# Eight-stage transformer kernel: three window batches in flight, and requests, dummy matmuls and splits moved in six stages

## The chip, the cores and the metric

One core of one Trainium2 chip runs the whole program in one launch. The metric is the device time of a run in microseconds. The kernel before took 1695.46 us, the median of 3 runs (1694.0 to 1697.7).

## The reference, cut to what matters

x has 8 batches of 56 rows and 256 columns; the context has 8 batches of 1500 rows and 256 columns. Four layers follow one another, each an attention and a feed-forward part with a residual sum:

```
x = x + L0_xattn(layernorm(x), ctx, itok, ...)   # window attention: 16 heads, 9 context rows around an index
x = x + L0_ffn(layernorm(x), W1, W2)             # lookup feed-forward
x = x + L1_xattn(layernorm(x), ctx, mask)        # memory attention, one head over 1500 rows
x = x + L1_ffn(...)                              # mixture of experts
x = x + L2_xattn(layernorm(x), ctx, ctx, ...)    # linear attention: feature sums of the context
x = x + L2_ffn(...)                              # quantised feed-forward
x = x + L3_xattn(layernorm(x), ctx, Wq, Wk, Wv, Wo)  # full attention, 16 heads of 128
x = x + L3_ffn(...)                              # mixture of experts
```

In L0 the queries and keys are low-rank: q_lat = x W_dq (96 columns), keys and values come from a 64-column latent of the gathered context rows plus a rotary part of 64 columns. In L3 each head's scores are folded to x (Wq Wk^T) ctx^T, and its output is (attn ctx) Wv Wo.

## The kernel before, in words

Each stage is one block: all engines meet at its end, and the next stage's first instructions come after that. Inside a block the engines run their own lists and wait on semaphores. The order is setup (line 198), window attention (271), lookup feed-forward (716), memory attention with the feature sums of linear attention (820), mixture of experts (2230), linear attention (1283), quantised feed-forward (1494), full attention (1715), mixture of experts again, store. x stays in on-chip memory, two batches to a tile of 128 partitions (x_rows). Each stage begins with a layer norm: VectorE's statistics (142 to 156), GpSimd's power for the reciprocal root (161), TensorE's transposes (169) and ScalarE's copies to xn_cols (176).

**Setup** clears x_rows, loads x on SP's and ScalarE's queues and ident on SP's, and ends when all have landed.

**Window attention.** SP requests six index tables, then the key weights, w_dq, w_uq_t, w_uk_t, w_qr, rope_q, and last w_uv_t and w_o. TensorE makes the rotary key weights (398), turns the normalised rows (169), projects down to q_lat (404), multiplies w_uq_t by w_uk_t head by head into w_abs (409, "absorb"), and makes eight pairs of heads' queries (420, 422), which VectorE rotates (630 to 636) into q_cat. The value and output weights are multiplied (431) to w_vo. Then comes a loop over the 8 batches. A batch's context rows are gathered by GpSimd (376, four indirect DMAs), turned on TensorE (444, `turn_rows`, 12 transposes into PSUM banks 0 to 2), copied by ScalarE (557) and VectorE (647), projected (452, 455, `project`, 4 + 4 matmuls), finished as keys by ScalarE (562) and VectorE (653, 656, 657), turned to values (463, `turn_keys`, bank 4) and copied (566), multiplied with the queries that GpSimd staged (386; 473, `score`, 16 matmuls), scaled and masked with a row maximum by VectorE (663, 668), exponentiated by ScalarE (575, eight with sums), normalised by VectorE (673, 675), turned (483, `turn_probs`, 8 transposes), copied (582), mixed with the values (495, `mix`, 16 matmuls) and stored to lat (681). The loop is rolled, two batches to a turn, and at batch b TensorE does

```
turn_rows(b + 1); project(b + 1); turn_probs(b); turn_keys(b + 1); score(b + 1); mix(b)
```

so two batches are in work. `scores` and `neg_max` have one buffer. After the loop the output projection (522, 64 matmuls) reads all of lat.

**Lookup feed-forward.** SP requests its two weight matrices (f_w1, f_w2: 1 MB each) at the stage's start; the first matmul is line 757.

**Memory stage.** SP requests the context transposed (ctx_t) of batch 0, the weights and masks, ctx_t of batch 1, then byte masks, ctx_r and more. The scores of a pair of batches (950) need both ctx_t, the staged queries (924), and the keys behind them (988) need the split weights (1103 on ScalarE, 1166 on VectorE). TensorE's list of this stage is straight-line code over the 8 batches.

**Linear and quantised stages.** Linear attention begins with the norm and query projections (1324). The quantised stage turns weights (1554, 1563), then the quantised x (1570), projects up (1581, 64 matmuls), waits for VectorE's hidden values of all four row pairs, and then goes pair by pair through transposes (1593) and the down projection (1600).

**Full attention.** For 16 heads a folded weight is made: weights arrive eight heads in a set (a_w, 1787), are split into a high and a low fp32r part (1999 ScalarE, 2096 VectorE) and multiplied. SP then requests context rows (a_raw, 1797), split by ScalarE at 1993. The tail multiplies per head the mixed rows by Wv in fp32 (1955, `value`, 4 matmuls), splits the result (2083, 2211) and multiplies by Wo in split parts (1964, `output`, 12 matmuls of 256 columns).

## Time and profile before

The profiled execution took 1700.07 us; the trace's span is 1698.3 us, with a mean granted TensorE clock of 0.946 of full speed. Engines' busy time over the span: TensorE 1507.7 us (89%), its weight loads 1279.2, VectorE 1021.0 (60%), ScalarE 706.4 (42%), GpSimd 201.1 (12%); DMA moved 108 MB.

| stage | from to, us | TensorE busy | VectorE | ScalarE | GpSimd | clock |
|---|---|---|---|---|---|---|
| setup | 0 to 6.7 | 0 | 0.92 | 0 | 0.19 | 1.00 |
| window attention | 6.7 to 193.8 | 137.22 | 93.62 | 63.48 | 46.07 | 0.95 |
| lookup | 193.8 to 234.6 | 30.87 | 19.59 | 6.97 | 1.05 | 0.87 |
| memory stage | 234.6 to 600 | 334.52 | 282.99 | 174.34 | 119.69 | 0.96 |
| mixture of experts | 600 to 736.5 | 124.89 | 91.60 | 61.65 | 1.05 | 0.94 |
| linear | 736.5 to 776 | 28.36 | 13.64 | 8.30 | 1.01 | 0.79 |
| quantised | 776 to 837 | 41.18 | 35.90 | 17.34 | 1.74 | 0.72 |
| full attention | 837 to 1530 | 659.05 | 373.74 | 298.37 | 29.29 | 0.97 |
| mixture of experts, store | 1530 to 1698 | 151.61 | 109.01 | 75.96 | 1.01 | 0.94 |

The busy times are sums of instructions of one engine in the stretch. A stage's length less TensorE's busy time is the time in which TensorE waited; the clock says how fast it was while it worked. Names of engines in the rows: PE is TensorE, DVE VectorE, ACT ScalarE, POOL GpSimd, SP SyncE; L444 is line 444.

### The profile page before, as it was taken

To read this page: it belongs to the slowest core of one execution; us is meant where nothing else is said; L and a number is where in the kernel's file an instruction comes from. 1 tells how busy PE (TensorE), PEld (TensorE's weight loads), DVE (VectorE), ACT (ScalarE), POOL (GpSimd) and SP (SyncE) were. 2 spreads that over 40 slices of the span, in tenths; PEclk is the share of its full clock that TensorE was granted. 3 is DMA by queue.
4 is the path that set the end of the run, shared out by engine and by line. 5 is a ranking of instruction groups with operands and counts; after the bars stand their busy time and mean duration, and the time that the engine had idled before them with its cause. 6 is when DMAs were issued, how large, how long until landed. Compare 5 with 4: busy or idle time off the path is not lost. (4 is left out here: it accounts for less than half of the span.)

```text
span 1698.3 us, 29077 instructions
## 1 busy us (share of the span) xinstructions
PE 1507.7 (89%) x11161; PEld 1279.2 (75%) x11161; DVE 1021.0 (60%) x1500; ACT 706.4 (42%) x1259; POOL 201.1 (12%) x210
## 2 busy tenths in 40 slices
PE   5776769999988979977478999999999999997998
PEld 3454548788867869956367999999998988776997
DVE  4654346777888866635566555655555555336665
ACT  1344115454544444523134444544544444224543
POOL 3231003000069800000000000000000000000000
PEclk9999779999998979987589999999999999998999
DMA  5110134212110033200131010111101120023331
GB/s 170 37 55 19 50 129 135 113 52 106 65 82 2 2 113 108 86 26 1 62 104 43 37 37 37 38 62 47 37 37 47 63 62 1 1 74 120 113 115 54
DMA packets 27777, 107.99 MB, mean 64 GB/s; under 512 B 5670, under 2 KB 7846, under 8 KB 23142
## 3 DMA queue, kind: packets, MB, share of 16 engines
q1 hardware_dynamic: 24486, 98.24, 17.2%
q0 software_dynamic: 2624, 7.77, 1.6%
q8 instruction: 78, 1.28, 0.3%
q10 hardware_dynamic: 560, 0.46, 0.1%
q14 instruction: 29, 0.24, 0.0%
HBM read 106.00 MB, written 0.46 MB: 63 GB/s over the span
## 5 line engine op out<-in xcount | busy, mean ns | idle before, releaser
L1903 PE MATMUL psum<-a_r_hi,a_p_store 125*128 125x256 f32 x1344 | 259.3, 278 | 1.4 <-issue 0.7
L1903 PEld LDWEIGHTS psum<-a_r_hi,a_p_store 125*128 125x128 f32 x1344 | 215.6, 188 | 7.9 <-issue 0.9
L2053 ACT CAST a_p_store<-psum 125x512 fp32r<-125x512 f32 x168 | 98.6, 587 | 284.8 <-PE psum L1919 284.7
L2179 DVE TENSOR_TENSOR a_p_store<-psum,a_p_store 125x512 fp32r<-125x512 f32 x168 | 116.2, 691 | 158.0 <-ACT a_p_store L2053 158.0
L1903 PE MATMUL psum<-a_r_lo,a_p_store 125*128 125x256 f32 x672 | 186.1, 277 | 0.0
L1123 ACT ACTIVATE c_feat<-psum 125x512 f32<-125x512 f32 x192 | 99.2, 603 | 93.1 <-PE psum L1020 90.9
L1256 DVE SCALAR_TENSOR_TENSOR c_w_all<-c_feat,c_mask_now,c_w_all 125x1024 f32<-125x1024 f32 x88 | 119.3, 1355 | 25.8 <-ACT c_feat L1123 22.3
L1880 PE MATMUL psum<-a_t_hi,a_q_hi 128*128 128x500 f32 x336 | 131.2, 446 | 3.0 <-issue 3.0
L1903 PEld LDWEIGHTS psum<-a_r_lo,a_p_store 125*128 125x128 f32 x672 | 126.6, 188 | 6.2
L2157 DVE TENSOR_REDUCE a_neg_max<-psum 128x1 f32<-128x1500 f32 x56 | 96.4, 1721 | 32.6 <-DVE a_inv L2171 19.5
L1880 PE MATMUL psum<-a_t_lo,a_q_hi 128*128 128x500 f32 x336 | 104.3, 392 | 0.0
L1880 PE MATMUL psum<-a_t_hi,a_q_lo 128*128 128x500 f32 x336 | 104.1, 391 | 0.0
L1919 PE MATMUL psum<-ident,a_prob 128*125 128x128 f32 x672 | 101.5, 273 | 2.2 <-DVE a_p_store L2179 1.9
L2328 PE MATMUL psum<-m_x_hi,m_w_hi 128*128 128x448 f32 x256 | 95.8, 374 | 2.1 <-DVE m_prod L2447 1.8
L2328 PE MATMUL psum<-m_x_lo,m_w_hi 128*128 128x448 f32 x256 | 95.2, 372 | 0.0
L2328 PE MATMUL psum<-m_x_hi,m_w_lo 128*128 128x448 f32 x256 | 95.0, 371 | 0.0
L1830 POOL COPY a_q_tile<-a_q_all 128x256 f32 x56 | 28.2, 506 | 550.4 <-DVE a_q_lo L2151 487.2
L1919 PEld LDWEIGHTS psum<-ident,a_prob 128*125 128x125 f32 x672 | 87.7, 186 | 3.9 <-issue 3.8
L2036 ACT ACTIVATE a_prob<-psum,a_neg_max 128x1500 f32<-128x1500 f32 x56 | 85.3, 1523 | 10.8 <-DVE a_neg_max L2157 10.8
L2447 DVE TENSOR_TENSOR m_prod<-m_gate_silu,psum 128x448 f32<-128x448 f32 x64 | 39.7, 621 | 74.5 <-ACT m_gate_silu L2400 74.4
L2343 PE MATMUL psum<-m_w_hi,m_hid_hi 128*128 128x256 f32 x256 | 73.7, 288 | 7.8 <-DVE m_hid_lo L2503 7.8
L1880 PEld LDWEIGHTS psum<-a_t_hi,a_q_lo 128*128 128x128 f32 x336 | 63.7, 189 | 13.3
(340 smaller groups left out, 3552.3 us busy)
## 6 DMA issues: line engine op xcount, KB each, us to landing
m_w<-in_m_pack SPq DMA_DIRECT2D x64, 448.0 KB, 3.3
c_ctx_t<-in_ctx_t SPq DMA_DIRECT2D x8, 1500.0 KB, 6.9
c_ctx_r<-in_ctx_r SPq DMA_DIRECT2D x8, 1500.0 KB
a_raw<-in_ctx_t SPq DMA_DIRECT2D x8, 1500.0 KB
a_raw<-in_ctx_r SPq DMA_DIRECT2D x8, 1500.0 KB
a_w<-in_a_w SPq DMA_DIRECT2D x32, 256.0 KB, 2.7
w_o<-in_w_o SPq DMA_DIRECT2D x1, 2048.0 KB, 17.8
f_w<-in_f_w SPq DMA_DIRECT2D x2, 1024.0 KB, 5.9
```

The costliest lines, as they stand in the source:

```text
L1123: act.activation(feat[:, u % 2, x, h, :], ps[0:KP, bank_of(u, 2 * x + h), :], ACT.Relu) \
L1256: dve.scalar_tensor_tensor(feat_sum[:, :, :], feat[:, u % 2, x, :, :], mask_now[:, t + x:t + x + 1], feat_sum[:, :, :], ALU.mult, ALU.add) ...
L1880: ins = pe.matmul(ps[:, 3 * (x % 2) + k, 0:KN], q[:, x % 2, c, :], t[:, b, c, k * KN:(k + 1) * KN], start=(m == 0), stop=(m == len(product ...
L1903: ins = pe.matmul(ps[:, 7, 0:D], p[:, t, :], v[:, t, :], start=(t == 0 and m == 0), stop=(t == KT - 1 and m == 2))
L1919: ins = pe.transpose(ps[0:KP, 6, y * P:(y + 1) * P], prob[:, x % 2, t * KP:(t + 1) * KP], core.ident[:, :])
L2036: act.activation(prob[:, x % 2, :].rearrange("p (k n) -> p k n", k=3), ps[:, 3 * (x % 2):3 * (x % 2) + 3, 0:KN], ACT.Exp, bias=neg_max[:, ...
L2053: act.copy(p_hi[:, 4 * u:4 * u + 4, :].rearrange("p t n -> p (t n)"), ps[0:KP, 6, :]).then_inc(p_hi_ready, 1)
L2157: dve.tensor_reduce(neg_max[:, x % 2:x % 2 + 1], ps[:, 3 * (x % 2):3 * (x % 2) + 3, 0:KN], AXIS.XY, ALU.max, negate=True).then_inc(maxed, 1)
L2179: dve.tensor_tensor(p_lo[:, p4, :].rearrange("p t n -> p (t n)"), ps[0:KP, 6, :], p_hi[:, p4, :].rearrange("p t n -> p (t n)").bitcast(F32 ...
L2328: ins = pe.matmul(packed(ps[:, 2 + 2 * k + s % 2, 0:TOK]), wt[:, s, at], tok(xt, c), start=(c == 0 and m == 0), stop=(c == DC - 1 and m == 2))
L2343: ins = pe.matmul(ps[:, t // 2, (t % 2) * D:(t % 2 + 1) * D], h[:, s % 2, t * P:(t + 1) * P], wt[:, s, 4 * P:4 * P + D], start=(first and ...
L2447: dve.tensor_tensor(prod[:, s % 2, :], gate_silu[:, s % 2, :], ps[:, 4 + s % 2, 0:TOK], ALU.mult).then_inc(product, 1)
```

## The change

It has six parts.

1. Setup is gone as a block. Its clears, x and ident move into window attention's block. SP now requests ident, x, w_kvc_t, w_kr2, w_dq, w_kvc, w_qr, rope_q, then the index tables, w_uv_t, w_o; ScalarE's queue requests half of x, w_uq_t and w_uk_t. Absorb stands before the down projection, and lat is cleared first on VectorE instead of after the queries.
2. The window loop is written out for the 8 batches, three of them in work; `scores` and `neg_max` have two buffers, the values are turned in bank 2, the two halves of w_vo and the output projection (banks 3 and 4) are placed between the batches.
3. In the lookup stage SP requests what the memory stage's SP requested first (both ctx_t, weights, masks), behind f_w1 and f_w2. The buffers are opened before the lookup stage.
4. `keep_busy` puts dummy bf16 matmuls of 128 x 512 on TensorE: 8 at the end of the first mixture of experts, 11 at the start and 8 at the end of linear, 24, 22 and 8 in quantised, 22 and 10 at the start of full attention.
5. In full attention SP requests all sets of folding weights before context rows 0, and in the tail the next set of weights waits for its low part to be made rather than for the output matmuls.
6. `value` in the tail becomes six fp32r matmuls of split parts instead of four fp32; ScalarE and VectorE make the split parts of Wv (512 columns with Wo's instead of 256) and of the mixed rows (896 columns); its loop is written out for 16 heads.

```diff
+    def load_memory_inputs(self, sp):
+        sp.dma_start(self.ctx_t[:, 0, :, :], dram["ctx_t"][0]).then_inc(self.memory_t_in[0], DMA)
...
+        sp.dma_start(self.ctx_t[:, 1, :, :], dram["ctx_t"][1]).then_inc(self.memory_t_in[1], DMA)
+    def keep_busy(self, pe, n, bank=5):
+        for _ in range(n):
+            pe.matmul(self.psum[:, bank, :], self.idle[:, 0:P], self.idle[:, :], start=True, stop=True)
...
@@ window_attention, TensorE
             core.ln_tensor(pe, k_ln)
+            pe.wait_ge(absorb_in, DMA * 2)
+            for h in range(H):
+                ins = pe.matmul(ps[0:QC, 3 + h // 8, (h % 8) * KVC:(h % 8 + 1) * KVC],
+                                w_uq_t[:, h, :], w_uk_t[:, h, :], start=True, stop=True)
+            ins.then_inc(comp_mm, 1)
             pe.wait_ge(core.ln_cols, core.cols_ready(k_ln))
+            pe.wait_ge(down_in, DMA)
...
+            value_output(0)
+            pe.wait_ge(q_rot, 2 * HH)
+            pe.wait_ge(q_abs, 1 + 2 * HH)
+            turn_rows(0)
+            project(0)
+            value_output(1)
+            turn_rows(1)
+            pe.wait_ge(comp_ready, 5)
+            score(0)
+            project(1)
+            turn_keys(0)
+            turn_rows(2)
+            for b in range(B):
+                score(b + 1)
+                project(b + 2)
+                turn_keys(b + 1)
+                if b >= B - 2:
+                    output(b - (B - 2))
+                if b == B - 1:
+                    output(2)
+                turn_probs(b)
+                turn_rows(b + 3)
+                mix(b)
+            output(3)
...
@@ window_attention, ScalarE
+            for b in range(B):
                 exps(b)
+                latent_keys(b + 2)
+                values(b + 1)
                 turned_probs(b)
+                turned_rows(b + 3)
@@ window_attention, VectorE
+            dve.memset(core.x_rows[:, :, :], 0.0).then_inc(zeroed, 1)
+            dve.memset(core.minus_half[:, :], -0.5).then_inc(halves, 1)
+            link(dve.memset(core.idle[:, :], 0.0))
+            link(dve.memset(lat[:, :, :], 0.0))
+            dve.wait_ge(x_loaded, DMA * B)
...
+            for b in range(B):
+                scored(b + 1)
                 normalise(b)
+                rotary_keys(b + 2)
+                turned_table(b + 3)
                 mixed(b)
@@ lookup_ffn
             sp.dma_start(w2[:, :, :], dram["f_w2"]).then_inc(w_in, DMA)
+            core.load_memory_inputs(sp)
@@ quantised_ffn, TensorE
+            core.keep_busy(pe, 24, bank=0)
             for i in range(PAIRS):
                 pe.wait_ge(x_quant, i + 1)
...
             pe.wait_ge(hid_ready, PAIRS)
+            core.keep_busy(pe, 22)
@@ full_attention, SP
-            next_weights(1)
+            with sp.Fori(1, turns) as i:
+                next_weights(i)
             context_rows(0)
-            with sp.Fori(2, turns) as i:
-                next_weights(i)
...
-                    sp.wait_ge(out_mm, Z + (i - 1) * WS + s + 1)
+                    sp.wait_ge(w_lo_ready, Z + H + (i - 1) * WS + s + 1)
@@ full_attention, TensorE
+            core.keep_busy(pe, 22)
             core.ln_tensor(pe, k_ln)
+            core.keep_busy(pe, 10)
...
                 for c in range(DC):
-                    ins = pe.matmul(packed(ps[:, 2 + s % 2, 0:TOK]), w[:, s, c * P:(c + 1) * P],
-                                    q_all[:, c, :, bass.ds(n * S, S)], start=(c == 0), stop=(c == DC - 1))
+                    for m, (wt, x) in enumerate(split(w_parts, mixed_parts)):
+                        ins = pe.matmul(ps[:, 2 + s % 2, 0:TOK], wt[:, s, c * P:(c + 1) * P], x[:, s % 2, c, :],
+                                        start=(c == 0 and m == 0), stop=(c == DC - 1 and m == 2))
@@ full_attention, ScalarE (VectorE makes the low parts in the same order)
+            def split_outputs(n):
...
+                act.copy(w_hi[:, s, :], w[:, s, :]).then_inc(w_hi_ready, 1)
+                act.wait_ge(mix_kept, Z + B * RT)
+                act.wait_ge(v_mm, Z + n - 1)
+                act.copy(mixed_hi[:, s % 2, :, :].rearrange("p c (b q) -> p c b q", b=B),
+                         q_all[:, :, :, n * S:(n + 1) * S]).then_inc(mixed_hi_ready, 1)
```

## Rows read from the trace of the kernel before

**Rows 1.** Window loop: stretch, length, busy PE, PEld, DVE, ACT, POOL; clock, DMA share, GB/s.

```profile
58.00:163.00 105.00, 77.56 (x471) 51.10 (x468) 54.77 (x67) 45.36 (x159) 31.77 (x31) 0.95 0.16 45
```

**Rows 2.** Timeline of the front: start, length, engine, line, operation, idle before.

```profile
7.19 1.54 DVE L142 BATCH_NORM_STATS2 bn<-x_rows 128x6 f32<-128x256 f32 x4 [5.26 <-PEq L203]
...
17.67 3.73 PE L404 MATMUL psum<-xn_cols,w_dq 128*96 128x512 f32 x4 [1.16 <-ACT xn_cols L176]
22.89 5.38 PE L409 MATMUL psum<-w_uk_t,w_uq_t 128*96 128x64 f32 x32 [1.49 <-DMA rope_q<-in_c_rope_q]
29.47 1.83 PE L420 MATMUL psum<-q_lat,w_abs 96*128 96x448 f32 x2 [1.19 <-ACT w_abs L540]
...
56.94 3.47 DVE L642 MEMSET lat<- 128x4096 f32 x1 [0.92 <-DVE q_cat L636]
```

**Rows 3.** DMA issues of the first 60 us: KB each, median us to landing.

```profile
w_uk_t<-in_w_uk_t SPq DMA_DIRECT2D x1, 512.0 KB, 6.6
```

**Rows 4.** Timeline of TensorE: one batch of the loop, and the last row transposes.

```profile
85.34 1.51 PE L444 MATMUL psum<-ident,got 126*128 126x126 f32 x12
88.27 1.96 PE L452 MATMUL psum<-got_t,w_key 128*128 128x504 f32 x4 [1.43 <-DVE got_t L647]
90.16 1.90 PE L455 MATMUL psum<-got_t,w_key_sw 128*64 128x504 f32 x4
92.54 0.99 PE L483 MATMUL psum<-ident,prob 112*126 112x112 f32 x8 [0.47 <-DVE prob L675]
94.68 0.66 PE L463 MATMUL psum<-ident,keys 128*126 128x128 f32 x4 [1.16 <-DVE keys L657]
95.17 1.89 PE L473 MATMUL psum<-keys,q_now 128*112 128x126 f32 x16
96.99 0.99 PE L495 MATMUL psum<-prob_t,vals 126*64 126x112 f32 x16
...
151.99 1.51 PE L444 MATMUL psum<-ident,got 126*128 126x126 f32 x12
```

**Rows 5.** Timeline of TensorE: the end of the window stage.

```profile
171.01 1.75 PE L483 MATMUL psum<-ident,prob 112*126 112x112 f32 x8 [6.31 <-DVE prob L675]
...
175.95 15.77 PE L522 MATMUL psum<-w_vo,lat 128*128 128x256 f32 x64 [0.72 <-DVE lat L681]
```

**Rows 6.** Line 675 alone: shortest, median, longest ns, first and last start.

```profile
L675 DVE TENSOR_TENSOR prob<-prob,inv x8: 1207/1208/2494, 75.7 to 169.7; 112x1008 f32<-112x1008 f32 x8
```

**Rows 7.** Timeline of the lookup stage: its first matmul.

```profile
201.36 2.58 PE L757 MATMUL psum<-xn_cols,f_w 128*128 128x448 f32 x3 [3.35 <-DMA f_w<-in_f_w]
```

**Rows 8.** Timeline of the memory stage's start.

```profile
240.79 0.40 POOL L924 COPY c_q_pair<-xn_cols 128x256 f32<-128x256 f32 x1 [3.64 <-ACT xn_cols L176]
...
246.95 0.69 DVE L1166 TENSOR_TENSOR c_wf_lo<-c_w_all,c_wf_hi 128x512 fp32r<-128x512 f32 x1
249.09 7.92 PE L950 MATMUL psum<-c_ctx_t,c_q_pair 128*64 128x500 f32 x24 [9.47 <-DMA c_ctx_t<-in_ctx_t]
```

**Rows 9.** Busy time by stretch: linear's start, and two stretches of quantised.

```profile
739.50:746.00 6.50, 4.95 (x12) 3.00 (x13) 1.00 (x4) 1.07 (x2) 0.00 (x0) 0.50 0.39 122
789.50:798.00 8.50, 7.29 (x29) 6.48 (x30) 1.14 (x4) 1.55 (x3) 0.00 (x0) 0.60 0.01 2
813.50:830.50 17.00, 13.89 (x54) 11.38 (x54) 12.31 (x20) 2.71 (x9) 0.00 (x0) 0.50 0.00 0
```

**Rows 10.** Timeline of full attention's start.

```profile
844.99 1.05 POOL L161 TENSOR_TENSOR rstd<-var_eps,minus_half 128x4 f32<-128x4 f32 x1 [36.23 <-issue]
```

**Rows 11.** Timeline of ScalarE in full attention's folds.

```profile
878.60 0.62 ACT L1999 CAST a_t_hi<-a_w 128x512 fp32r<-128x512 f32 x1 [9.63 <-DMA a_w<-in_a_w]
```

**Rows 12.** Busy time by stretch: full attention's tail.

```profile
1478.50:1528.50 50.00, 50.00 (x255) 35.46 (x255) 15.23 (x32) 13.21 (x31) 0.00 (x0) 0.97 0.21 63
```

**Rows 13.** Timeline of TensorE in the tail: two output matmuls, nine apart.

```profile
1489.65 0.28 PE L1964 MATMUL psum<-a_t_hi,a_head_lo 128*128 128x256 f32 x1
...
1490.70 0.28 PE L1964 MATMUL psum<-a_t_hi,a_head_lo 128*128 128x256 f32 x1
```

More of the change, by code:

```diff
@@ L77, in __init__ @@
         self.ident = sb("ident", [P, P])
+        self.idle = sb("idle", [P, 512], BF16)
         self.bn = sb("bn", [P, PAIRS, 6])
@@ L395, in _ @@
                 pe.sem_inc(x, Z)
-            pe.wait_ge(fold_in, DMA * 4)
+            pe.wait_ge(fold_in, DMA * 3)
             for c in range(DC):
@@ L406, in _ @@
             ins.then_inc(q_mm, 1)
-            pe.wait_ge(query_in, DMA * 4)
-            for h in range(H):
-                ins = pe.matmul(ps[0:QC, 3 + h // 8, (h % 8) * KVC:(h % 8 + 1) * KVC],
-                                w_uq_t[:, h, :], w_uk_t[:, h, :], start=True, stop=True)
-            ins.then_inc(comp_mm, 1)
+            pe.wait_ge(query_in, DMA * 2)
             pe.wait_ge(q_abs, 1)
@@ L494, in mix, with output @@
                     for k in range(2):
-                        ins = pe.matmul(ps[k * KVC:(k + 1) * KVC, 7, at], vals[:, s, g, :], prob_t[:, k, at],
+                        ins = pe.matmul(ps[k * KVC:(k + 1) * KVC, 7, at], vals[:, b % 2, g, :], prob_t[:, k, at],
                                         start=True, stop=True)
                 ins.then_inc(lat_mm, 1)
-            def step(i, s, more=True):
-                b, after = 2 * i + s, (i + s, 1 - s)
-                if more:
-                    turn_rows(b + 1, *after)
-                    project(b + 1)
-                turn_probs(b)
-                if more:
-                    turn_keys(b + 1, 1 - s)
-                    score(b + 1, 1 - s)
-                mix(b, s)
-            turn_rows(0, 0, 0)
-            project(0)
-            turn_keys(0, 0)
-            score(0, 0)
-            with hinted_loop(pe, 0, PAIRS - 1) as i:
-                for s in range(2):
-                    step(i, s)
-            for s in range(2):
-                step(PAIRS - 1, s, more=(s == 0))
-            pe.wait_ge(lat_ready, Z + B)
-            pe.wait_ge(comp_ready, 5)
-            for i in range(PAIRS):
+            def output(i):
+                pe.wait_ge(lat_ready, Z + 2 * i + 2)
                 for j in range(HH):
-                    ins = pe.matmul(ps[:, i // 2, (i % 2) * D:(i % 2 + 1) * D], lat[:, j, i * P:(i + 1) * P],
+                    ins = pe.matmul(ps[:, 3 + i // 2, (i % 2) * D:(i % 2 + 1) * D], lat[:, j, i * P:(i + 1) * P],
                                     w_vo[:, j, :], start=(j == 0), stop=(j == HH - 1))
@@ L525, in _ @@
                     ins.then_inc(out_mm, 1)
+            pe.wait_ge(out_in, DMA * 2)
+            value_output(0)
[22 more added lines that the diff above has]
+            output(3)
         @block.scalar
         def _(act):
+            load_rows(act, 0)
+            for dst, src in ((w_uq_t, "w_uq_t"), (w_uk_t, "w_uk_t")):
+                act.dma_start(dst[:, :, :], dram[src]).then_inc(absorb_in, DMA)
             for x in (got_t_ready, key_latent, val_ready, exped, prob_t_ready):
@@ L546, in _, with value_output @@
                              .rearrange("p (n q) -> p n q", q=GQ)).then_inc(q_abs, 1)
-            for a in range(2):
+            def value_output(a):
                 act.wait_ge(comp_mm, 3 + a)
@@ L891, in _ @@
         def _(sp):
-            sp.dma_start(ctx_t[:, 0, :, :], dram["ctx_t"][0]).then_inc(t_in[0], DMA)
-            for dst, src in weights + ((b_k[:, :], "c_b_k"), (mask2[:, :, :], "c_mask2")):
-                sp.dma_start(dst, dram[src]).then_inc(w_in, DMA)
-            sp.dma_start(ctx_t[:, 1, :, :], dram["ctx_t"][1]).then_inc(t_in[1], DMA)
             for k in range(2):
@@ L1969, in output @@
                 ins.then_inc(out_mm, 1)
-            with hinted_loop(pe, 0, turns) as i:
-                for s in range(WS):
-                    value(i * WS + s, i, s)
-                    if s:
-                        output(i * WS + s - 1, s - 1)
-                output(i * WS + WS - 1, WS - 1)
+            for n in range(H):
+                value(n, n % WS)
+                if n:
+                    output(n - 1, (n - 1) % WS)
+            output(H - 1, WS - 1)
         @block.scalar
@@ L2651, in program @@
         core = Core(nc, ctx, dram)
-        setup(core)
         with ExitStack() as early:
             for stage in STAGES_A:
+                if stage is lookup_ffn:
+                    core.open_memory_inputs(early)
                 if stage is memory_attention_and_features:
```

299 lines of the change are left out of this document (163 added, 136 removed).

## The prediction

> **What bounds the kernel now.** I read the page's busy shares first: TensorE is busy for 89% of the span, so only stretches in which it waits or runs at the lower of its two clock levels (1.2 instead of 2.4 GHz) can give time back. The slices of the page show where these are: the first fifth, and a few short dips later. Then I went stage by stage, with the view of busy time by stretch, the timeline and the waits. Six places matter.
>
> The window stage's loop holds 77.56 us of TensorE work in 105 us, while VectorE has 54.77, ScalarE 45.36 and GpSimd 31.77 [rows 1]: no engine is full, so a chain of dependences sets the pace. One batch shows it: seven pieces of TensorE work, and 1.43, 0.47 and 1.16 us of idling for VectorE ahead of three of them [rows 4]. At the loop's end the last batch has nothing beside it: TensorE idles 6.31 us for the normalised probabilities, and the output projection starts at 175.95 and takes 15.77 [rows 5]. Ahead of the loop the first query matmul comes at 29.47 [rows 2]. The memory stage idles 9.47 us for its second context [rows 8]. The linear and quantised stages have stretches at half clock [rows 9], and full attention's tail is the opposite case, TensorE 50.00 of 50.00 us busy [rows 12], so that only less work shortens it.
>
> **The front of the window stage.** Statistics start at 7.19, released by the end of the setup block; the 32 absorb matmuls start at 22.89 after waiting 1.49 us for a DMA and take 5.38, and the first query matmul starts at 29.47 after another 1.19 [rows 2]. The change lets the statistics wait for x alone (estimate 0.5 to 1 us earlier), requests w_uk_t on ScalarE's queue in the beginning (it lands 6.6 us after its issue [rows 3], so at about 11 to 13 instead of some 19), and runs the absorb matmuls before the down projection. TensorE then has, from the turned rows' end (about 13, estimate), 5.38 of absorb and 3.73 of down projection [rows 2] and a copy: the first query matmul at 22 to 23. Gain 6 to 8; I take 7. The clearing of lat, 3.47 us at 56.94 on VectorE [rows 2], moves to its front, where the DMA of x hides it; if x lands sooner than the clear ends, up to 3 of the 7 are lost. The index tables are requested later, beside work that does not read them.
>
> **The loop.** In order of a batch the pieces are 1.51, 1.96, 1.90, 0.99, 0.66, 1.89 and 0.99 [rows 4], sum 9.90 us; one batch takes (151.99 - 85.34)/5 = 13.33. The new order puts score(b+1), project(b+2), turn_keys(b+1) ahead of turn_probs(b), and turn_rows(b+3) ahead of mix(b). Does each find its input? score(b+1) needs keys that VectorE finished during the batch before. project(b+2) needs rows turned a batch before. turn_probs(b) is the tight one: TensorE reaches it 1.89 + 3.86 + 0.66 = 6.4 us after the batch's start, and by then ScalarE must have done eight exponentials and VectorE the scoring of the next batch and the normalising. With ScalarE's 45.36 us over about 7.5 batches (6.0 each) and VectorE's 54.77 (7.3 each) [rows 1] I walk it to about 6.2 us: it just fits, with nothing to spare. turn_rows(b+3) needs a gather begun two batches earlier; GpSimd's 31.77 us over 7 batches are 4.5 each, far below 10. So the pace becomes TensorE's own, about 9.9.
>
> Sum over the stretch: from 58.00 to the end of the output projection at 175.95 + 15.77 = 191.72 are 133.7 us. TensorE's work in it is 77.56 [rows 1], 3.5 for the last batch's two pieces (two of 1.75 each, one of them shown), 15.77 for the output [rows 5], about 97; the new code interleaves the output with the last two batches, whose waits it covers. I add 3 us for filling the pipeline (the first batches' copies and exponentials have nothing in front) and get 100: gain 34. Bounds: 36.7 with no wait at all; and 10 if the pace of 13.33 stays and only the 13 us between 163 and the output are filled. The stage together: 41, from 16 to 45.
>
> A rule speaks against it. Row: the normalising multiplication takes 1208 ns, but once, beside GpSimd's work, 2494 [rows 6]. The Trainium skill, page "SBUF — State Buffer", section "Who interferes with whom", says that a VectorE operation with two SBUF inputs and a GpSimd operation that reads SBUF take a shared port pair by an exclusive lock, so that the later one stands still; the row agrees with that. In the change GpSimd's copies and gathers fall into a batch of 9.9 instead of 13.3 us, and the normalising has no slack. By the row one collision in eight stays (1.3 us in all); if each batch collided it would be 8 x 1.29 = 10 us. I take the row; the other is a rival.
>
> **The lookup and the memory stage.** Now the query block is ready at 240.79 + 0.40, and the score matmuls start at 249.09, released by the second context's DMA [rows 8]. The change puts both contexts and the weights into SP's queue at the lookup stage's start, some 40 us earlier, so the scores start at about 241.3 and end at 249.2. Behind them on TensorE stand the keys, which need the last split weight (246.95 + 0.69 = 247.6 [rows 8]): nothing late next, since ScalarE's split still follows its own column copies at the same time. Gain 7.8 at most; I take 7.7. On SP's queue f_w stays ahead of the contexts. TensorE already waits 3.35 us for it [rows 7]. If transfers of one queue shared the engines evenly instead of going in order, the 2 MB of f_w would move beside 3.8 MB and take up to as long again as now, from 193.8 to 201.36, 7 us: range 0 to 7.8.
>
> **Dummy matmuls.** Linear: in its first 6.5 us TensorE has 4.95 us at half clock [rows 9]; at full it would be 2.5 less, but a DMA wait lies in the middle; gain 0 to 2, I take 1. Quantised, up projection: 7.29 us of work at a granted 0.60 [rows 9]; with half of it lost to the lower level, I take 3. Down projection: there three of four pairs take 17.00 us, 5.67 each, at 0.50; VectorE has 12.31 us in them, 4.1 per pair [rows 9], so at full clock VectorE sets 4.1 and 3 x 1.57 = 4.7 go. The 24 dummies stand in the gap before the x transposes, and I allow 0.2 for a delay of these. Quantised together 7.5, from 3 (the clock falls anyway during VectorE's chains) to 9. Full attention: its first rows are normalised only after GpSimd at 844.99, which had idled 36.23 us, by the profile for nothing [rows 10]; the 22 dummies lie beside this and cost nothing; the first folds at the higher clock: 1, from -1 to 3 as in the neighbouring stages. If GpSimd's pause moves with the code, this moves too.
>
> **SP's order in full attention.** ScalarE waits 9.63 us until 878.60 for folding weights [rows 11], because the context rows move ahead of them. With the weights first that wait goes, and the rows come later, when ScalarE's split of them, standing in its order among the last folds, waits instead. The stall moves by its own length; I take 0, bounds -5 and +5 (half of the wait, either way).
>
> **The tail.** A head takes 50.00/16 = 3.13 us [rows 12]. fp32r matmuls of 256 columns start (1490.70 - 1489.65)/9 = 0.117 us apart [rows 13]; the 12 output matmuls of a head are 1.40, so the four fp32 ones of value() about 1.6. Six of 448 columns in fp32r are 6 x 0.117 x 448/256 = 1.23. The head becomes 2.65; 16 x 0.48 = 7.7. New on ScalarE and VectorE: the columns per head go from 704 (448 + 256) to 1856 (448 + 512 + 896); their 13.21 and 15.23 us over 16 heads [rows 12] become 2.2 and 2.5 per head, just under 2.65. Off go about 2 us for the first head's split, which has no cover, and some for VectorE so near the bound: I take 5, from 0 to 8.
>
> **Sum.** 41 + 7.7 + 1 + 7.5 + 1 + 0 + 5 = 63.2 us. The profiled execution took 1700.07, so 1636.9; the median of the runs is 4.6 lower, 1695.46, and so I predict 1632.
>
> **Rivals.**
> (a) The window loop does not reach TensorE's pace. turn_probs has no slack: each us that exponentials or normalising are later adds 8. Halfway between 9.9 and 13.33 it costs 14: 1646. Collisions like the one of 2494 ns [rows 6] in each batch cost the 10 us reckoned above: 1642. For it: VectorE and ScalarE would be busy 6 to 7.5 us of 9.9 in a long chain. Against it: the straight order gives each piece nearly a batch of distance.
> (b) The dummies do not hold the clock, or delay work, and the tail becomes VectorE's: 1 + 7.5 + 1 + 5 shrink to 3: 1643.
> (c) The moved requests collide: f_w late by as much as the contexts come early, 1640; with SP's order at -5, 1645. Here the change does not do what it says.
> (d) Slower: the code that is no longer a loop has to be fetched, and engines stand still for it. Price: GpSimd's pause before 844.99 [rows 10], of which some 6 us are explained by no dependence (estimate: the stage begins at 837, and its statistics take little over 1 us). It decides from 63/6, some ten such pauses on the path; 16 would give 1632 + 96 = 1728. Against it: the loop of before shows TensorE no pause at its turns [rows 4], and the memory stage's straight-line code keeps TensorE busy for 334.52 of 365.4 us (the table of stages). The Trainium skill, page "Runtime: NRT & Kernel Launch", section "Instruction fetch mechanics", says that fetching goes ahead in sequence and that taken branches break it: by that rule the change would rather save pauses, though the trace shows none here to save.
>
> **How the numbers follow.** The forecast 55%, (a) 22%, (b) 10%, (c) 9%, (d) 4%. With all gains at their upper ends (45 + 7.8 + 2 + 9 + 3 + 5 + 8 = 80) the time is about 1615; (a) with the pace nearly unchanged, 24 us, and some of (b) give 1667. The range is 1612 to 1668. About 0.2%, 3.4 us, is what can be told from no change. Cases that end within it need the losses of (a), (b) and (c) together or a few of (d): 2%. Slower by more: 3%. Faster 95%.
>
> **What would show it.** Starts of the row transposes 9.8 to 10.2 us apart in the middle batches, no idle time ahead of the probability transposes, and TensorE's last window matmul at about 150. If VectorE's normalising ends that wait in each batch, (a) is right. The first query matmul at 22 to 23. Memory scores some 7 us after their stage's start, f_w not later than now. A granted clock of 1.00 in both quantised stretches. In full attention the wait for weights gone and one for context rows of like length in its place. A head of the tail every 2.65 us. The prediction is wrong if the stage ends later than 170, or if "issue" idling appears in the straight code.

## The result, and the profile after

The changed kernel took 1631.07 us, the median of 4 runs (1628.52 to 1631.52), against 1696.58 for the kernel before beside it: a ratio of 0.9615, 95% interval 0.9598 to 0.9632. The prediction was 1632. The profiled execution's span is 1629.2 us, 69.1 less than before.

Where the 69.1 us lie is seen best between marks that both kernels have: the starts of GpSimd's power operation in each stage's norm (line 161 before, 185 after). Each number is the difference of two such starts in one profiled execution.

| from norm to norm | before | after | difference | predicted |
|---|---|---|---|---|
| window attention | 185.15 | 137.13 | -48.0 | -41 |
| lookup | 41.55 | 42.19 | +0.6 | 0 |
| memory stage | 364.49 | 355.12 | -9.4 | -7.7 |
| mixture of experts | 137.45 | 138.67 | +1.2 | 0 |
| linear | 38.72 | 37.73 | -1.0 | -1 |
| quantised | 68.19 | 60.96 | -7.2 | -7.5 |
| full attention | 688.28 | 681.39 | -6.9 | -6 |
| mixture of experts, store | 165.03 | 166.59 | +1.6 | 0 |

The sum is -69.1, predicted -63.2. How much of such a difference is the change has to be read with care: the last stage's code is not changed at all, and over the fourteen profiles of this study that stage took 164.65 to 167.02 us. The first mixture of experts fell into two groups, near 137.3 and near 138.7, each with kernels that have dummies and kernels that have none. A stage's difference of 2 us in one pair of profiles says nothing.

The page after, its busy shares and two lines of its slices (each digit a tenth of a 40th of the span):

```profile
PE 1498.5 (92%) x11301; PEld 1274.7 (78%) x11306; DVE 1043.6 (64%) x1517; ACT 722.2 (44%) x1275; POOL 197.8 (12%) x210
...
PE   6997799999889799887879999999999999888998
...
PEclk9998999999999799999989999999999999998999
```

TensorE's busy time is nearly what it was (1507.7 before), but part of it is now dummy matmuls. Without them the changed kernel is busy for 1475.2 us in a span of 1631.4 (the run without dummies, below). So about half of the gain is time in which TensorE has none of the program's own work, some 156 us instead of 191, and half is work that takes 32 us less.

The timeline of the changed kernel (start, length, engine, line, operation, idle before and its releaser). Lines have moved: 652 is the clear of lat, 166 the statistics, 198 the turning of the normalised rows, 449 the product of value and output weights (w_vo), 464 is `turn_rows`, 509 `turn_probs`, 521 `mix`, 727 the normalising, 400 GpSimd's staging of queries, 802 the lookup's first matmul, 989 the memory scores, 2042 the split of context rows.

```profile
3.60 3.47 DVE L652 MEMSET lat<- 128x4096 f32 x1 [0.92 <-DVE idle L651]
...
7.11 1.54 DVE L166 BATCH_NORM_STATS2 bn<-x_rows 128x6 f32<-128x256 f32 x4
...
13.11 1.22 PE L412 MATMUL psum<-w_kr,w_kvc_t 64*128 64x128 f32 x4 [13.11 <-DMA w_key<-in_w_kvc]
...
14.26 1.97 PE L198 MATMUL psum<-ident,xn_rows 128*128 128x128 f32 x8
...
16.02 5.27 PE L419 MATMUL psum<-w_uk_t,w_uq_t 128*96 128x64 f32 x32
...
24.52 0.99 PE L437 MATMUL psum<-q_lat,w_abs 96*128 96x448 f32 x2 [0.72 <-issue]
...
48.26 1.51 PE L464 MATMUL psum<-ident,got 126*128 126x126 f32 x12 [0.88 <-DVE q_cat L682]
...
54.55 1.89 PE L449 MATMUL psum<-w_o,w_uv_t 128*64 128x256 f32 x14
...
91.48 1.49 PE L464 MATMUL psum<-ident,got 126*128 126x126 f32 x12
...
98.20 0.94 POOL L400 COPY q_now<-q_cat 128x896 f32<-128x896 f32 x1
98.43 1.78 DVE L727 TENSOR_TENSOR prob<-prob,inv 112x1008 f32<-112x1008 f32 x1
100.27 0.99 PE L509 MATMUL psum<-ident,prob 112*126 112x112 f32 x8 [0.35 <-DVE prob L727]
101.09 1.49 PE L464 MATMUL psum<-ident,got 126*128 126x126 f32 x12
102.51 0.99 PE L521 MATMUL psum<-prob_t,vals 126*64 126x112 f32 x16
...
108.03 1.21 DVE L727 TENSOR_TENSOR prob<-prob,inv 112x1008 f32<-112x1008 f32 x1
...
110.13 1.49 PE L464 MATMUL psum<-ident,got 126*128 126x126 f32 x12
...
139.96 3.72 PE L529 MATMUL psum<-w_vo,lat 128*128 128x256 f32 x16 [0.72 <-DVE lat L733]
...
154.06 14.83 PE L802 MATMUL psum<-xn_cols,f_w 128*128 128x448 f32 x32 [4.29 <-DMA f_w<-in_f_w]
...
193.39 0.40 POOL L963 COPY c_q_pair<-xn_cols 128x256 f32<-128x256 f32 x1 [3.64 <-ACT xn_cols L205]
193.84 6.69 PE L989 MATMUL psum<-c_ctx_t,c_q_pair 128*64 128x500 f32 x24 [1.62 <-POOL c_q_pair L963]
...
757.99 1.84 PE L1643 MATMUL psum<-q_wd_cols,q_hid_cols 128*128 128x256 f32 x12 [0.99 <-ACT q_hid_cols L1683]
...
781.22 1.05 POOL L185 TENSOR_TENSOR rstd<-var_eps,minus_half 128x4 f32<-128x4 f32 x1 [29.88 <-issue]
...
830.96 1.04 ACT L2042 CAST a_r_hi<-a_raw 125x1024 fp32r<-125x1024 f32 x1 [9.80 <-DMA a_raw<-in_ctx_r]
```

The reader is to see, from the top: the queries begin at 24.52 instead of 29.47 [rows 2], and the first row transposes at 48.26. One batch, from 101.09 to 110.13, takes 9.04 us, where it took 13.33 [rows 4]. The three batches before it, from 72.27 on, took 9.61 each (the last of them from 91.48): their normalising lasted 1.78 instead of 1.21 us, and TensorE waited for it. The last output matmuls end at 143.68 instead of 191.72 [rows 5]. The memory scores wait for their queries only [rows 8]. GpSimd's pause ahead of full attention's norm is still there [rows 10], and ScalarE waits 9.80 us for context rows where it waited 9.63 for weights [rows 11].

Busy time by stretch (columns as in [rows 1]). From the first row transposes to the end of the output projection, first the kernel before, then the changed one:

```profile
58.18:191.72 133.54, 98.36 (x578) 68.61 (x576) 61.01 (x76) 49.60 (x177) 31.77 (x31) 0.92 0.13 35
```

```profile
48.26:143.68 95.42, 89.66 (x592) 62.08 (x592) 59.83 (x75) 49.48 (x178) 31.78 (x32) 1.00 0.18 50
```

In the changed kernel, the up projection of the quantised stage, and the tail, to be read beside [rows 9] and [rows 12]:

```profile
735.00:748.00 13.00, 12.03 (x64) 11.74 (x64) 5.51 (x6) 3.42 (x6) 0.00 (x0) 0.87 0.00 0
...
1411.20:1458.20 47.00, 45.76 (x292) 42.63 (x292) 37.30 (x49) 30.68 (x49) 0.00 (x0) 0.96 0.24 68
```

### The profile page after: what moved, and what is told of

Read it like the earlier page. It is cut to its first block and busy times, and to the rows that moved or that the text cites. A ratio compares the mean times of both kernels' runs of the same rounds, so it can differ in the third digit from the quotient of the medians.

```text
span 1629.2 us, 29154 instructions
## 1 busy us (share of the span) xinstructions
PE 1498.5 (92%) x11301; PEld 1274.7 (78%) x11306; DVE 1043.6 (64%) x1517; ACT 722.2 (44%) x1275; POOL 197.8 (12%) x210
## 5 line engine op out<-in xcount | busy, mean ns | idle before, releaser
L2469 ACT ACTIVATE m_gate_silu<-psum 128x448 f32<-128x448 f32 x64 | 34.9, 545 | 91.8 <-PE psum L2395 91.7
```

## Experiments

**The old loop written out.** In the kernel before, the loops over pairs of batches are Python loops:

```diff
-            with hinted_loop(pe, 0, PAIRS - 1) as i:
+            for i in range(PAIRS - 1):
```

(the same on ScalarE and VectorE).

> The kernel before with its window loop written out (same order, two batches in work, one score buffer); nothing else is changed. Theory (the order of work gives the gain): a batch still takes about 13.3 us, since the chain of dependences is the same; time within 2 us of the kernel before. Rival (straight code gives the gain, because the turns of a rolled loop cost fetching): the batches come closer to 12 us and the time falls by 8 us or more. Rival (straight code costs fetches): pauses with no releaser appear and the time rises.

Measured: 1696.5 us (10 runs), ratio to the kernel before 0.9997, interval 0.9972 to 1.0021. By the starts of the row transposes in the timeline, five batches of the middle take 68.13 us, 13.63 each (single ones 12.64 to 14.30), where they took 13.33 before:

```profile
82.12 1.51 PE L444 MATMUL psum<-ident,got 126*128 126x126 f32 x12
...
150.25 1.51 PE L444 MATMUL psum<-ident,got 126*128 126x126 f32 x12
...
815.22 3.22 PE L1598 MATMUL psum<-q_wd_cols,q_hid_cols 128*128 128x256 f32 x12 [0.99 <-ACT q_hid_cols L1637]
820.60 1.84 PE L1598 MATMUL psum<-q_wd_cols,q_hid_cols 128*128 128x256 f32 x12 [0.99 <-ACT q_hid_cols L1637]
```

Writing the old loop out is worth nothing and costs nothing that can be told from noise, so what the loop gained comes from the new order with its buffers and placements. Rival (d) is out for this loop. So is a gain by fewer broken fetches, which the Trainium skill ("Runtime: NRT & Kernel Launch", "Instruction fetch mechanics") would have allowed; no run here shows one. The last two rows are used below.

**One score buffer in the new loop.**

```diff
-                if b >= 2:
-                    dve.wait_ge(exped, Z + 2 * GROUPS * (b - 1))
-                dve.scalar_tensor_tensor(scores[:, b % 2, :, :], ...
+                dve.wait_ge(exped, Z + 2 * GROUPS * b)
+                dve.scalar_tensor_tensor(scores[:, 0, :, :], ...
...
```

(neg_max and ScalarE's reads likewise.)

> The changed kernel with one buffer for scores and row maxima in the window loop, so that a batch's scoring waits for the exponentials of the batch before. Theory (the normalising has no slack): scoring starts about 1.2 us later in a batch, the turning of probabilities waits for it, and a batch takes 10.3 to 10.8 instead of 9.6 us: 5 to 9 us slower, 1636 to 1640. Rival (TensorE alone sets the pace and the second buffer is not needed): within 2 us of 1631.

Measured: 1640.42 us (1635.91 to 1642.37), ratio to before 0.9643, interval 0.9614 to 0.9673. The window stage took 146.40 us, 9.3 more than the changed kernel. TensorE's timeline:

```profile
85.47 0.98 PE L509 MATMUL psum<-ident,prob 112*126 112x112 f32 x8 [1.17 <-DVE prob L726]
...
95.89 0.98 PE L509 MATMUL psum<-ident,prob 112*126 112x112 f32 x8 [1.17 <-DVE prob L726]
...
770.80 3.23 PE L1642 MATMUL psum<-q_wd_cols,q_hid_cols 128*128 128x256 f32 x12 [0.99 <-ACT q_hid_cols L1682]
```

A batch takes 10.42, with 1.17 us of waiting for the normalising. The chain through the normalising has no slack, as the prediction had it, and the second buffer carries some 9 us of the gain. Which share the third batch in work and the placing of the output projection have of the rest was not tested one by one.

**The memory stage's requests put back.** SP's call of load_memory_inputs moves from the lookup stage to the front of the memory stage.

> The changed kernel with the memory stage's requests put back into the memory stage. Theory: the memory stage gives back the 9.4 us by which it was shorter, and the lookup stage gains the 0.6 us by which it was longer: 8.7 us slower than the changed kernel, about 1640. If f_w was late because the contexts moved beside it, the wait ahead of the lookup's first matmul falls from 4.29 to about 3.4 us; if it was late because of something else in the new front, it stays at 4.3.

Measured: 1634.51 us (1629.21 to 1635.66), ratio 0.9609, interval 0.9578 to 0.9641; in the median 3.4 slower than the changed kernel, less than expected. TensorE's timeline:

```profile
154.55 1.83 PE L801 MATMUL psum<-xn_cols,f_w 128*128 128x448 f32 x2 [3.86 <-DMA f_w<-in_f_w]
...
201.74 6.62 PE L989 MATMUL psum<-c_ctx_t,c_q_pair 128*64 128x500 f32 x24 [8.81 <-DMA c_ctx_t<-in_ctx_t]
```

The wait for the second context is back, and the memory stage takes 361.73. With late requests it took 364.49, 362.20 and 361.73 in three profiles, with early ones 355.07 to 356.96 in eleven: about 7 us, not 9.4. In this profile two later stages were 0.9 and 1.4 us shorter than in the changed kernel's, which is how they vary anyway. The wait for f_w is 3.86 us without the contexts in the queue; with them it is 4.29 here and 3.73 to 4.32 over the eleven profiles. So requests behind f_w hardly slow it, and the rival of shared transfers is out. Why it is above 3.35 [rows 7] in all kernels with the new front was not tested.

**No dummies**, in the changed kernel:

> The changed kernel without any dummy matmul. Theory: linear gets 1.0 us longer, quantised 7.2, the start of full attention's folds about 2: about 1641. In the stretches of the up and down projections the granted clock falls back to 0.5 to 0.6. Rival (the dummies hold back real work as much as they give): less than 5 us. Side question: both mixture of experts stages became 1.2 and 1.6 us longer in the changed kernel; if the dummies did that, the first gets shorter here; if the moment at which the clock rises after a stage's start is a matter of chance, the two move in either direction.

Measured: 1632.62 us (1631.86 to 1637.23), ratio 0.9613, interval 0.9582 to 0.9643: 1.5 us slower in the median, not 10. Its busy shares, with no dummies among them:

```profile
PE 1475.2 (90%) x11193; PEld 1266.5 (78%) x11193; DVE 1043.3 (64%) x1517; ACT 722.3 (44%) x1275; POOL 199.0 (12%) x210
```

The linear stage took 37.55 (37.73 with dummies) and quantised 64.20. The first fold to the first score took 57.37 us after 56.12. The dummies gave much less than the pair of first profiles says; the reason stands in the rows of the down projection. With the same code for this stage, three of four pairs ran at half clock in the kernel before (3.23 us for 12 matmuls), and one of four in the written-out kernel (3.22, then 1.84). With dummies all four ran at 1.84 in the changed kernel, and two at 3.23 in the kernel with one score buffer. The changed kernel's own second profile (the run "again" below) has one pair that is partly slow:

```profile
755.37 2.87 PE L1643 MATMUL psum<-q_wd_cols,q_hid_cols 128*128 128x256 f32 x12 [0.99 <-ACT q_hid_cols L1683]
```

So where the clock falls is not fixed by the code. Over the profiles with the quantised stage otherwise as here, it took 59.77 to 64.87 with dummies, median 60.7 (seven), and 63.61, 64.20 and 68.19 without: 3.5 us by the medians. Of the four profiles without dummies each has at least one slow pair, of the ten with dummies three have one.

**Context rows between the sets of weights again**, in the changed kernel:

```diff
+            next_weights(1)
+            context_rows(0)
-            with sp.Fori(1, turns) as i:
+            with sp.Fori(2, turns) as i:
                 next_weights(i)
-            context_rows(0)
```

> The changed kernel with the old order of requests in full attention: context rows 0 between the second and the third set of folding weights. Theory (the stall only moves): ScalarE again waits about 9 us for folding weights instead of 9.80 for context rows; the stage and the time stay within 2 us of the changed kernel, 1629 to 1633. Rival (the new order gives part of the 6.9 us by which the stage became shorter): 3 us or more slower.

Measured: 1633.58 us (1633.02 to 1634.43), ratio 0.9633, interval 0.9602 to 0.9664: 2.5 us slower in the median. ScalarE waits for weights:

```profile
813.41 0.62 ACT L2049 CAST a_t_hi<-a_w 128x512 fp32r<-128x512 f32 x1 [10.38 <-DMA a_w<-in_a_w]
```

TensorE's largest wait in the folds is 7.80 us here and 8.38 in the changed kernel; from norm to scores it is 65.18 and 63.17. The stall moves, as predicted, but the new place is 2 us cheaper. Why was not tested.

**Context rows in two transfers.**

```diff
-                sp.dma_start(raw_r, dram["ctx_r"][b]).then_inc(raw_in, DMA)
+                sp.dma_start(raw_r[0:120, :, :], dram["ctx_r"][b][0:120]).then_inc(raw_in, DMA)
+                sp.dma_start(raw_r[120:KP, :, :], dram["ctx_r"][b][120:KP]).then_inc(raw_in, DMA)
...
```

(ScalarE's waits count three transfers instead of two.)

> The changed kernel with full attention's context rows (125 partitions) requested as two transfers, 120 and 5 partitions. Theory (the stall is there because a transfer of 125 partitions moves on 5 of 16 DMA engines: DMA share 0.30): 120 partitions spread over 15, the rows arrive in about 5 us instead of 13, ScalarE's wait of 9.80 and TensorE's of 8.38 go nearly: 6 to 9 us faster, about 1624. Rival (the wait comes from the place in the queue): less than 2 us.

Measured: 1625.82 us (1625.11 to 1630.56), ratio 0.9584, interval 0.9554 to 0.9615. While the rows move, by stretch, first the changed kernel, then this one (the last two columns are the DMA share and GB/s):

```profile
817.40:831.00 13.60, 8.06 (x40) 7.11 (x38) 6.02 (x11) 1.98 (x5) 0.00 (x0) 0.90 0.35 132
```

```profile
817.40:826.00 8.60, 8.34 (x41) 7.32 (x39) 6.24 (x11) 2.15 (x4) 0.00 (x0) 1.00 0.90 209
```

The DMA share rises from 0.35 to 0.90, but the rate from 132 to 209 GB/s only. The Trainium skill ("DMA: Bandwidth & Descriptors", "Why a DMA increments its semaphore by 16 and not by 1") says that the number of engines is the largest up to 16 that divides the outermost size: by that 5 for 125, 15 for 120. Both shares agree with it roughly (5/16 is 0.31, 15/16 is 0.94). ScalarE's wait falls from 9.80 to 6.71, TensorE's from 8.38 to 5.26, the time from norm to scores from 63.17 to 60.22. The kernel is 5.2 us faster in the median, a little less than expected; the waits did not go nearly, as the theory had it, but fell by 3 us. The profiled execution is the slowest of the four, so where the other 2 us lie is not shown.

**GpSimd's extra power** behind its last reduction over partitions:

```diff
             pool.partition_all_reduce(all_peak2[:, 1:2], ...)
+            pool.tensor_tensor(touch[:, :], core.rstd[:, :], core.minus_half[:, :], ALU.pow).then_inc(touched, 1)
+            pool.wait_ge(touched, 1)
```

> The changed kernel with one more GpSimd power of 128 x 4 in the quantised stage, behind its last reduction over partitions, where GpSimd has nothing else to do. Theory: GpSimd's pause of some 6 us ahead of its first operation in full attention belongs to going back from the reduction over partitions to ordinary operations; it moves to the quantised stage, where nobody waits, and full attention starts 6 us sooner: about 1625. Rival (the pause is a fetch of code that the burst of DMA at the stage's start holds up): it stays, no difference.

Measured: 1622.4 us (1620.79 to 1624.74), ratio 0.9564, interval 0.9532 to 0.9597: 8.7 faster in the median. GpSimd's timeline:

```profile
747.38 0.35 POOL L1584 PARTITION_ALL_REDUCE q_all_peak<-q_all_peak  x1 [22.17 <-DVE q_all_peak L1704]
755.35 2.05 POOL L1585 TENSOR_TENSOR q_touch<-rstd,minus_half 128x4 f32<-128x4 f32 x1 [7.62 <-issue]
775.34 1.01 POOL L185 TENSOR_TENSOR rstd<-var_eps,minus_half 128x4 f32<-128x4 f32 x1 [17.94 <-DVE var_eps L176]
```

The pause of 7.62 us stands now behind the reduction, in a stretch where no DMA moves, and the norm's power starts at once. So the pause, the price of rival (d), comes with the first ordinary operation after a reduction over partitions; a burst of DMA is not needed for it. The profile shows what stands ahead of it on GpSimd, in the changed kernel at 773.2 (the norm's line), here at 747.7 (the extra power's):

```profile
L185 POOLq MODIFY_POOL_CONFIG  x4: 11/11/11, 1.0 to 773.2; - x4
```

```profile
L1585 POOLq MODIFY_POOL_CONFIG  x2: 83/83/83, 747.7 to 747.7; - x2
```

The same instruction stands at 721.2 in the changed kernel, ahead of 5.65 us without a releaser before its first reduction, for which VectorE waits 3.01 us: the pause comes in either direction. The norm's power now starts 5.9 us earlier, but its transposes come 4.26 us behind it instead of 1.55, held up by the 22 dummies. Chance in other stages has a part in the 8.7: the window stage and the first mixture of experts are 1.4 and 1.6 us shorter in this profile.

**value in fp32** in the tail, still written out:

> The changed kernel with the tail of full attention computing value as before (four fp32 matmuls, no split of the mixed rows, weights released by the output matmuls), but still written out for 16 heads. Theory: the tail takes 4.6 us longer, 1636, with heads of about 2.95 to 3.1 us instead of 2.6 to 2.7. Rival (the written-out loop or the earlier weight requests gave the gain): less than 2 us.

Measured: 1631.86 us (1630.06 to 1632.43), ratio 0.9622, interval 0.9591 to 0.9654: 0.8 slower, not to be told from no change. The tail by stretch:

```profile
1410.10:1458.90 48.80, 48.80 (x261) 35.44 (x260) 16.94 (x33) 14.99 (x33) 0.00 (x0) 1.00 0.21 65
```

It takes 1.8 us longer than with the split value, not 4.6 as expected. From the tail's first matmul to its last it took 51.81 in the kernel before and 50.21 in the written-out kernel (whose tail is the same code), 48.81 here, and 47.05 to 47.39 in the profiles with the split. From head to head, by the first output matmul of each, first the kernel before (four heads apart, since their distances alternate), then this one, then the changed kernel:

```profile
1495.56 0.38 PE L1964 MATMUL psum<-a_t_hi,a_head_hi 128*128 128x256 f32 x1
...
1507.67 0.38 PE L1964 MATMUL psum<-a_t_hi,a_head_hi 128*128 128x256 f32 x1
```

```profile
1426.46 0.63 PE L2012 MATMUL psum<-a_t_hi,a_head_hi 128*128 128x256 f32 x1
...
1429.37 0.63 PE L2012 MATMUL psum<-a_t_hi,a_head_hi 128*128 128x256 f32 x1
```

```profile
1414.42 0.44 PE L2005 MATMUL psum<-a_t_hi 128*128 128x448 f32 x1 [1.24 <-DVE a_t_lo L2268]
...
1426.38 0.28 PE L2014 MATMUL psum<-a_t_hi,a_head_hi 128*128 128x256 f32 x1
...
1429.03 0.28 PE L2014 MATMUL psum<-a_t_hi,a_head_hi 128*128 128x256 f32 x1
```

A head takes 3.03, 2.91 and 2.65 us. So the split saves some 4 us over the heads, and gives 2 of them back ahead of the first, where TensorE waits 1.24 us for VectorE's low part of the mixed rows.

**The pauses taken out together**: the extra power, the rows in two transfers and between the sets, 10 dummies instead of 22 ahead of full attention's norm. With it the changed kernel again, and two variants.

> The changed kernel once more, as the measure for the three others of this call: 1629 to 1632. In the profile the quantised stage takes 60 to 61 us if the clock stays up through the down projection, 64 to 65 if it falls there, as it did in one of the runs with dummies.

> The changed kernel with GpSimd's extra power behind its last reduction, context rows requested as 120 and 5 partitions, these requests between the second and third set of folding weights, and 10 instead of 22 dummies ahead of full attention's norm. Theory: the extra power gives 6 to 9 us, as it did alone; the folds, 63.2 us with one transfer and 60.2 with two behind all weights, go to 57 or less, since rows and weights then land before anybody wants them; fewer dummies let the norm's transposes start up to 2 us sooner: 13 to 17 us in all, about 1616. Rival (the two transfers between the sets still hold the weights up): the wait for folding weights stays above 4 us, about 1620.

> The kernel before this one in the list with four more dummy matmuls in each of the four waits of 0.99 us in the down projection. Theory (TensorE's waits between the pairs let the clock fall in some executions): it stays up in the quantised stage, 0 to 4 us in an execution, on the average 1 to 2 faster. Rival (they hold up the down projection at half clock): 1 to 3 us slower.

> The same kernel as the second of this list, without any dummy matmul. This measures what all dummies are worth where the pauses are gone. Theory: quantised 63 to 65 us less GpSimd's 6, instead of 60 to 61 less 6; the linear stage and the first folds half to one and a half us more each: 4 to 6 us slower than with them. Rival (the moment at which the clock rises and falls is mostly chance, so that dummies move it about without much gain): within 2 us.

| kernel | median of 5, us | runs | ratio to before, interval |
|---|---|---|---|
| changed kernel again | 1630.74 | 1628.53 to 1630.93 | 0.9595 (0.9570 to 0.9619) |
| pauses taken out | 1617.92 | 1617.71 to 1621.37 | 0.9524 (0.9500 to 0.9548) |
| and four more dummies per pair | 1620.47 | 1619.71 to 1622.51 | 0.9537 (0.9513 to 0.9561) |
| and no dummies | 1626.25 | 1623.68 to 1631.04 | 0.9575 (0.9547 to 0.9602) |

The second beats the changed kernel by 12.8 us. TensorE's wait in its folds is 2.92 us; ScalarE still waits for weights:

```profile
801.96 0.62 ACT L2054 CAST a_t_hi<-a_w 128x512 fp32r<-128x512 f32 x1 [5.47 <-DMA a_w<-in_a_w]
```

From norm to scores it takes 60.03 in its profile and 58.43 in the next kernel's, whose folds have the same code; with the two transfers behind all weights it was 60.22. The 57 of the theory is not reached, and the rival of that run holds: the wait stays above 4 us, and the order gave at most 2 us more. Four more dummies per pair are no gain (the intervals overlap). They do not hold up the down projection either: its pairs follow each other every 3.67 us with them and 3.68 without, all at the higher clock in both profiles. Without dummies it is 8.3 us slower, where 4 to 6 were expected, and beyond the ranges, while the changed kernel lost only 1.5 without them. The profiles show 5.3 of the 8.3: the quantised stage takes 57.52 instead of 53.30, norm to scores 61.08 instead of 60.03. Why dummies are worth more here than in the changed kernel is open.

## Why the prediction was right, and which terms were off

**The time was right, with terms that make up for each other.** The window stage gave 7 us more than reckoned, the order of requests 2 more; quantised and the tail gave about 4 and 2 less than their terms, once chance between executions is taken out. The 1 us of the linear stage is in the table, but it is not the dummies': without them that stage took 37.55 us, no more than with them. That 1631 came out for 1632 is in part luck.

**The window loop's mechanism held, its size was too small.** The step was "TensorE's own pace, about 9.9", from 13.33. The pace is 9.61 in three batches and 9.04 where nothing collides. The 9.90 was a sum of durations, and in the timeline these overlap: of two consecutive rows the second starts about 0.1 us before the first ends (101.09 + 1.49 is 102.58, the next starts at 102.51). From start to start is the right measure. From the first row transposes to the end of the output it is 95.4 us (48.26 to 143.68) instead of 133.5 (58.18 to 191.72): 38 gained for 34 predicted. The prediction's 100 us were 97 of TensorE's work and 3 of filling. Measured are 89.7 and 5.8: the work of before had run at a granted clock of 0.92 in this stretch and now runs at 1.00 (98.4 x 0.92 is 90.5), which the prediction did not reckon with. No pause without a releaser appears on TensorE in the written-out loop.

**The front gave 9.9 us, not 7, and in part by other steps.** The step "statistics wait for x alone, 0.5 to 1 us earlier" failed: they start at 7.11 instead of 7.19, right behind the clear of lat (3.60 + 3.47 is 7.07), the case for which the prediction had put up to 3 us at risk. Whether x was there sooner the rows do not show. The turned rows end at 16.2, not at about 13, since TensorE first waits until 13.11 for w_kvc. So the first query matmul is 5.0 us earlier, not 7. But from there to the first row transposes it takes 23.7 instead of 28.7 us. The clock is up when the queries begin (0.99 us for the first pair of matmuls, 1.83 before [rows 2]), and the second half of w_vo, which stood ahead of the row transposes with a wait of its own, now comes behind the first of them (54.55). In the kernel before:

```profile
56.31 1.95 PE L431 MATMUL psum<-w_o,w_uv_t 128*64 128x256 f32 x16 [1.11 <-ACT w_vo L550]
58.18 1.51 PE L444 MATMUL psum<-ident,got 126*128 126x126 f32 x12
```

**Rival (a) happened, in small.** In three batches GpSimd's staging copy began about 0.23 us ahead of the normalising, which then took 1.78 instead of 1.21 us; TensorE waited 0.35 each time, and the batch took 9.61. Where the copy came at another moment, the normalising took 1.21 (108.03) and the batch 9.04. This is the exclusive lock that the Trainium skill describes ("SBUF — State Buffer", "Who interferes with whom"); the trace agrees, and the price here is 3 x 0.57, some 1.7 us in all, not 10.

**The memory stage**: mechanism as predicted, about 7 us for 7.7.

**Quantised**: the term of 7.5 was read from one execution of before, whose down projection ran three pairs at half clock. The same code ran one pair so in another execution. About 3.5 are the dummies', and the rest of the 7.2 is where the clock happened to fall. The sign "a granted clock of 1.00 in both quantised stretches" came in one: the up projection has 0.87 in the changed kernel's profile, after 0.81 before. In the down projection the pairs follow each other every 3.66 us, so the 4.1 us of VectorE that the prediction set as their floor were too high.

**SP's order**: the step "the stall moves by its own length" held for the stall, 9.80 for 9.63 us, and the net was 2 to 2.5, not 0.

**The tail**: 5 predicted, 4.8 in the pair of profiles (51.81 to 47.06). But of this the split value gave only 1.8. The written-out loop and what goes with it gave about 1.4 (50.21 to 48.81) and 1.6 is the difference between two executions of the same tail. The new head of 2.65 us was right, and so were the 2 us taken off for the first one. The term that was mis-sized is the old head: 50.00/16 = 3.13 is a share of a stretch that holds more than heads. From start to start it was 3.03, and 2.91 with the loop written out. The prediction's own pieces, 1.40 and 1.6, had said 3.0.

**What stays open**: what the dummies are worth on the average (1.5 us in one comparison, 8.3 in another), why the stall is cheaper behind the folds, and how the window stage's gain divides between the third batch in work, the placements and the clock.

## What to carry to other kernels

Where no engine is full and one waits for another in every round, put a round of other work between producer and consumer, give the data between them a second buffer, and take the new pace from start-to-start distances, not from summed durations. Before a stretch's gain is booked from one profile, look at the same stretch in a second execution: a clock that falls at another moment moved some 4 us here between kernels with the same code for that stage. A pause that no dependence explains is worth an experiment of one line: the extra power operation gave more than the moved requests did.

## What the runs showed of the hardware

- GpSimd's first ordinary operation after a reduction over partitions came 6 to 7.6 us late; placed where nobody waits, it held nothing up. A MODIFY_POOL_CONFIG instruction stands ahead of the pause, and another ahead of 5.65 us before the first reduction.
- A VectorE multiplication with two operands in on-chip memory, started 0.23 us after a GpSimd copy of 0.94 us, took 1.78 instead of 1.21 us.
- While a transfer to 125 partitions moved, the DMA share was 0.35 and the rate 132 GB/s; as two of 120 and 5 partitions, 0.90 and 209 GB/s.
- In the quantised stage the granted clock fell at different places of the same code in different executions, with and without dummy matmuls (the 12 matmuls of a pair took 1.84 or 3.23 us).
